# Sorted expert rows without a scaled copy, centred expert weights, and scattered results in a macaron block

## The diff under test

The gate and up weights are centred once on the chip (each weight column minus its mean over the 256 inputs, eight groups of matmuls, copied back by ScalarE and kept in `w_centred` for the second FFN). With them the experts take raw rows: the sorted gather reads the input (f1) or `x_late` (f2), a copy of the residual that the attention stores tile by tile. The inverse deviation times the router weight becomes one number per slot, `scale_of`, found by VectorE splitting the scale into three bfloat16 parts and TensorE sorting them with the one-hot matrices; SiLU takes it as its scale, the product of gate and up as its scalar. VectorE adds half the down product to the gathered raw row, and GpSimd scatters the finished tile to its tokens in `x_mid` (f1) or the output (f2); empty slots get an index out of bounds. There are eight buffers of gathered rows. The f1 residual is read back from `x_mid` in eight plain loads. ScalarE takes over the two copies of turned rows from VectorE.

```diff
+MID_LOADS = 8
 LAG = 3
 RING = 4
+HELD = 2 * RING
+PARTS = 3
...
+        x_mid = nc.dram_tensor("x_mid", [TOK, D], F32, kind="Internal").ap()
+        x_late = nc.dram_tensor("x_late", [TOK, D], F32, kind="Internal").ap()
+        w_centred = nc.dram_tensor("w_centred", [P, EXPERTS * DC * 2 * INNER], F32, kind="Internal").ap()
...
+            scale, rest = st[:, 4, :], st[:, 5, :]
+            dve.wait_ge(sem(f"scale_{tag}"), 1)
+            link(nc.vector.tensor_copy(scale_part[:, 0, :], scale))
+            link(nc.vector.tensor_tensor(rest, scale, scale_part[:, 0, :], ALU.subtract))
+            link(nc.vector.tensor_copy(scale_part[:, 1, :], rest))
+            link(nc.vector.tensor_tensor(rest, rest, scale_part[:, 1, :], ALU.subtract))
+            link(nc.vector.tensor_copy(scale_part[:, 2, :], rest))
+            for j in range(PARTS):
+                nc.vector.tensor_tensor(hot_scale[:, :, j, :], hot_hi,
+                                        scale_part[:, j, :].unsqueeze(2).to_broadcast(highs), ALU.mult) \
+                    .then_inc(sem(f"hot_scale_{tag}"), 1)
             dve.wait_ge(sem(f"tokens_{tag}"), 1)
-            parts = banks[5][:, 0:2 * SLOT_TILES].rearrange("p (a h) -> p a h", a=2)
+            parts = banks[5][:, 0:3 * SLOT_TILES].rearrange("p (a h) -> p a h", a=3)
             in_tile, ids = route_tmp(0)[:, 0:5, :], route_tmp(3)[:, 0:5, :]
             in_tile, ids = (v.rearrange("p t e -> p (t e)") for v in (in_tile, ids))
             link(nc.vector.tensor_copy(in_tile, parts[:, 1, :]))
             link(nc.vector.scalar_tensor_tensor(ids, parts[:, 0, :], float(P), in_tile, ALU.mult, ALU.add))
             nc.vector.tensor_copy(token_of[:, :], ids).then_inc(sem(f"token_of_{tag}"), 1)
+            link(nc.vector.scalar_tensor_tensor(in_tile, parts[:, 2, :], spare[:, 0:1], ids, ALU.mult, ALU.add))
+            nc.vector.tensor_scalar(token_to[:, :], in_tile, spare[:, 0:1], None, ALU.subtract) \
+                .then_inc(sem(f"token_to_{tag}"), 1)
             return u
+        def dve_slot_scales(dve, tag):
...
+            dve.wait_ge(sem(f"slot_scales_{tag}"), 1)
+            parts = banks[4][:, 0:PARTS * SLOT_TILES].rearrange("p (a h) -> p h a", a=PARTS)
+            nc.vector.tensor_reduce(scale_of[:, :], parts, AX_X, ALU.add).then_inc(sem(f"scale_of_{tag}"), 1)
...
+        def pe_slot_scales(pe, tag):
+            pe.wait_ge(sem(f"hot_scale_{tag}"), PARTS)
+            for t in range(NT):
+                last = nc.tensor.matmul(banks[4][:, 0:PARTS * SLOT_TILES], hot_lo[:, t, :],
+                                        hot_scale[:, t, :, :].rearrange("p a h -> p (a h)"),
+                                        start=(t == 0), stop=(t == NT - 1))
+            last.then_inc(sem(f"slot_scales_{tag}"), 1)
+        def pe_centre(pe, experts):
+            for e in experts:
+                if e >= 2:
+                    pe.wait_ge(sem("centred"), e - 1)
+                for c in range(DC):
+                    for d in range(DC):
+                        last = nc.tensor.matmul(banks[6 + e % 2][:, c * 2 * INNER:(c + 1) * 2 * INNER],
+                                                centre[:, int(c != d), :], gu_sb[:, e, d, :],
+                                                start=(d == 0), stop=(d == DC - 1))
+                last.then_inc(sem("centre_made"), 1)
+        def act_centre(act, experts):
+            for e in experts:
+                act.wait_ge(sem("centre_made"), e + 1)
+                nc.scalar.activation(gu_sb[:, e, :, :], banks[6 + e % 2].rearrange("p (c n) -> p c n", c=DC), ACT.Copy) \
+                    .then_inc(sem("centred"), 1)
...
-        def act_scaled_rows(act, tag):
...
-        def pool_sorted_rows(pool, tag):
-            for k in range(RING):
-                pool.wait_ge(sem(f"stored{k}_{tag}"), 16 * (NT // (2 * RING)))
+        def pool_rows(pool, tag, source, target):
+            def gather(t):
+                pool.indirect_dma_start(rows_in[:, t % HELD, :], None, source,
+                                        bass.IndirectOffsetOnAxis(ap=token_of[:, t:t + 1], axis=0)) \
+                    .then_inc(sem(f"in{t % HELD}_{tag}"), 16)
+            def scatter(t):
+                pool.wait_ge(sem(f"y_ready_{tag}"), t + 1)
+                pool.indirect_dma_start(target, bass.IndirectOffsetOnAxis(ap=token_to[:, t:t + 1], axis=0),
+                                        y_rows[:, t % RING, :], None, bounds_check=target.shape[0] - 1,
+                                        oob_is_err=False).then_inc(sem(f"y_stored{t % RING}_{tag}"), 16)
             pool.wait_ge(sem(f"token_of_{tag}"), 1)
+            for t in range(HELD):
+                gather(t)
+            pool.wait_ge(sem(f"token_to_{tag}"), 1)
             for t in range(SLOT_TILES):
-                k = t % RING
-                if t >= RING:
-                    pool.wait_ge(sem(f"in_turned_{tag}"), t - RING + 1)
-                pool.indirect_dma_start(rows_in[:, k, :], None, scaled_x[:, :],
-                                        bass.IndirectOffsetOnAxis(ap=token_of[:, t:t + 1], axis=0)) \
-                    .then_inc(sem(f"in{k}_{tag}"), 16)
+                scatter(t)
+                if t + HELD < SLOT_TILES:
+                    gather(t + HELD)
...
+            if tag == "f1":
+                pe.wait_ge(sem("centred"), EXPERTS)
             pe.wait_ge(sem(f"experts_loaded_{tag}"), 32)
...
-            def y_out(t, k):
...
+            def copy_in(t, k):
+                act.wait_ge(sem(f"in_turned_{tag}"), t + 1)
+                if old(t, 2):
+                    act.wait_ge(sem(f"gate_up_{tag}"), t - 1)
+                nc.scalar.activation(rows_t[:, k % 2, :], banks[k % 2][:, 0:D], ACT.Copy) \
+                    .then_inc(sem(f"rows_{tag}"), 1)
+            def copy_hidden(t, k):
+                act.wait_ge(sem(f"hid_turned_{tag}"), t + 1)
+                if old(t, 2):
+                    act.wait_ge(sem(f"down_{tag}"), t - 1)
+                nc.scalar.activation(hid_t[:, k % 2, :], banks[4 + k % 2][:, 0:P], ACT.Copy) \
+                    .then_inc(sem(f"hid_t_{tag}"), 1)
             def silu(t, k):
                 act.wait_ge(sem(f"gate_up_{tag}"), t + 1)
                 if old(t, 2):
                     act.wait_ge(sem(f"hid_{tag}"), t - 1)
-                nc.scalar.activation(silu_g[:, k % 2, :], banks[2 + k % 2][:, 0:INNER], ACT.Silu) \
+                nc.scalar.activation(silu_g[:, k % 2, :], banks[2 + k % 2][:, 0:INNER], ACT.Silu,
+                                     scale=scale_of[:, ds(t, 1)]) \
...
-            def store(t, k):
-                row = t * P if isinstance(t, int) else act.snap(t * P)
-                act.wait_ge(sem(f"y_ready_{tag}"), t + 1)
-                act.dma_start(sorted_y[ds(row, P), :], y_rows[:, k, :]).then_inc(sem(f"y_stored{k}_{tag}"), 16)
...
+                nc.vector.scalar_tensor_tensor(hid[:, k % 2, :], banks[2 + k % 2][:, INNER:2 * INNER],
+                                               scale_of[:, ds(t, 1)], silu_g[:, k % 2, :], ALU.mult, ALU.mult) \
+                    .then_inc(sem(f"hid_{tag}"), 1)
+            def add_rows(t, k):
+                dve.wait_ge(sem(f"down_{tag}"), t + 1)
+                if old(t, RING):
+                    r = k % RING
+                    dve.wait_ge(sem(f"y_stored{r}_{tag}"), 16 * (t // RING) if isinstance(t, int) else (t - r) * 4)
+                nc.vector.scalar_tensor_tensor(y_rows[:, k % RING, :], banks[6 + k % 2][:, 0:D], 0.5, rows_in[:, k, :],
+                                               ALU.mult, ALU.add).then_inc(sem(f"y_ready_{tag}"), 1)
...
-        def pool_gather(pool, tag):
...
+        def pool_fill_shift(pool):
+            pool.memset(shift_row.bitcast(F32), 0.0).then_inc(sem("q_fill"), 1)
+            pool.memset(shift_ones.bitcast(F32), 0.0).then_inc(sem("q_fill"), 1)
+            pool.wait_ge(sem("q_fill"), 2)
+            for a in range(2):
+                pool.memset(shift_ones[a * HD:a * HD + 1, :].bitcast(F32), 1.0).then_inc(sem("q_fill"), 1)
+        def sp_mid_loads(sp):
             for k in range(RING):
-                pool.wait_ge(sem(f"y_stored{k}_{tag}"), 16 * (SLOT_TILES // RING))
-            for t in range(NT):
-                k = t % RING
-                if t >= RING:
-                    pool.wait_ge(sem(f"ffn_added_{tag}"), t - RING + 1)
-                if tag == "f1" and t == NT // 2:
-                    pool.memset(shift_row.bitcast(F32), 0.0).then_inc(sem("q_fill"), 1)
-                    pool.memset(shift_ones.bitcast(F32), 0.0).then_inc(sem("q_fill"), 1)
-                    pool.wait_ge(sem("q_fill"), 2)
-                    for a in range(2):
-                        pool.memset(shift_ones[a * HD:a * HD + 1, :].bitcast(F32), 1.0).then_inc(sem("q_fill"), 1)
-                pool.indirect_dma_start(rows_back[:, k, :], None, sorted_y[:, :],
```

(164 more changed lines are left out.)

24 lines of the change are left out of this document (2 added, 22 removed).

## The program it belongs to

```python
def ffn(x):                                  # 8 experts, INNER 128, one expert per token
    logits = x @ gate_w.T
    sel, rw = argmax(logits), sigmoid(max(logits))
    out = 0
    for e in range(8):
        xs = x * (rw * (sel == e))[:, None]
        out += ((xs @ w_up[e].T) * silu(xs @ w_gate[e].T)) @ w_down[e].T
    return out

x = x + 0.5 * ffn(layernorm(x))              # "f1"
x = x + attention(layernorm(x))              # "att", 4 x 1024 tokens, 8 heads of 64
x = x + 0.5 * ffn(layernorm(x))              # "f2"
```

## Where the time went without the edit

| what | value |
|---|---|
| median of three runs | 1216.69 us |
| profiled execution, its own time and its span | 1218.49 us, 1216.7 us |
| busy PE, DVE, ACT, POOL, share of the span | 84%, 65%, 40%, 56% |
| mean granted TensorE clock, share of full | 0.925 |
| f1: token list cast at / first gather / first result copied | 76.74 / 78.96 / 90.98 us |
| f1: first gather back / first transpose of the attention | 155.05 / 171.29 us |
| f2: first gather / first result copied | 1089.90 / 1101.46 us |
| f2: first and last gather back begin / last addition begins | 1165.66, 1206.56 / 1210.26 us |
| indirect DMAs on GpSimd | 80 gathers and 64 gathers back |

### Profiler output for the unedited kernel

How to read it: one execution, slowest core, us unless ns; L and a number is a source line. 1 busy time by engine, 2 the same in 40 slices (tenths; PEclk the granted TensorE clock), 3 DMA queues, 4 the chain that set the end, 5 groups by cost and what they waited for, 6 DMA issues and landing times.

```text
span 1216.7 us, 17831 instructions
## 1 busy us (share of the span) xinstructions
PE 1017.7 (84%) x5480; PEld 588.0 (48%) x5481; DVE 793.2 (65%) x1211; ACT 488.8 (40%) x760; POOL 678.7 (56%) x385
## 2 busy tenths in 40 slices
PE   5839975499999989999998999999899999829920
PEld 4828842244444454444455444445454555618810
DVE  6565547757878756787874678787577662575522
ACT  1353431254544434444434444442454555263410
POOL 0025343177768717767762767765567778016555
PEclk9999957599999989999998999999999999859965
DMA  8054522100000100000010000001000200044555
GB/s 289 3 171 153 145 83 82 30 2 1 1 2 1 45 2 1 1 1 1 1 45 2 1 1 1 1 1 44 1 1 1 105 1 1 0 152 142 156 151 161
DMA packets 39484, 60.26 MB, mean 50 GB/s; under 512 B 5872, under 2 KB 33008, under 8 KB 38384
## 3 DMA queue, kind: packets, MB, share of 16 engines
q1 hardware_dynamic: 19424, 25.30, 5.9%
q0 software_dynamic: 6912, 18.88, 5.7%
q10 hardware_dynamic: 13072, 15.09, 3.5%
HBM read 30.81 MB, written 23.07 MB: 44 GB/s over the span
## 4 chain that ended last, share of the span: by engine, by line
PE 60%; DVE 10%; issue 9%; ACT 8%; POOL 8%; DMA 3%; ACTq 0%; DVEq 0%; POOLq 0%; SPq 0%
PE ps_o L928 14%; PE ps L913 9%; PE ps L560 6%; PE ps L720 5%; ACT arena_b L1120 5%; POOL arena_b L1322 5%; PE ps_x L700 4%; DVE maxes L726 4%; PE ps L916 3%; PE ps L1061 3%; POOL arena_b L675 3%; PE ps L197 2%; PE ps_x L949 2%; ACT rows_store L476 2%; PE ps L544 2%
## 5 line engine op out<-in xcount | busy, mean ns | idle before, releaser
L1322 POOL TENSOR_TENSOR arena_b<-arena_b 128x1024 f32<-128x1024 f32 x224 | 537.2, 2398 | 276.2 <-PE ps_o L928 169.5
L726 DVE TENSOR_REDUCE maxes<-ps 128x2 f32<-128x1024 f32 x256 | 311.8, 1218 | 184.8 <-PE ps L720 181.6
L1120 ACT ACTIVATE arena_b<-ps 128x1024 f32<-128x1024 f32 x256 | 255.8, 1024 | 191.0 <-PE ps L916 178.4
L928 PE MATMUL ps_o<-arena_b,latent_now 128*64 128x512 f32 x1024 | 261.6, 617 | 13.9 <-ACT arena_b L1120 5.2
L913 PE MATMUL ps<-q_split,keys_now 64*128 64x512 f32 x1536 | 224.1, 397 | 0.0
L509 POOL DMA_INDIRECT arena_b<-scaled_x,token_of x80 | 75.7, 947 | 178.5 <-issue 78.9
L913 PEld LDWEIGHTS ps<-q_split,keys_now 64*128 64x128 f32 x1536 | 147.7, 188 | 29.8 <-issue 2.4
L928 PEld LDWEIGHTS ps_o<-arena_b,latent_now 128*64 128x64 f32 x1024 | 53.1, 135 | 149.8 <-ACT arena_b L1120 132.7
L1239 DVE RECIPROCAL rows_store<-rows_store 128x256 f32<-128x256 f32 (+1 forms) x72 | 112.6, 1565 | 12.0 <-ACT rows_store L1131 12.0
L916 PE MATMUL ps<-q_shift 64*128 64x512 f32 x512 | 102.3, 394 | 0.0
L675 POOL DMA_INDIRECT arena_b<-sorted_y,slots x64 | 62.6, 978 | 67.0 <-DVE x_res L683 28.2
(11 more groups left out here) (175 smaller groups left out, 1128.3 us busy)
## 6 DMA issues: line engine op xcount, KB each, us to landing
sorted_y<-arena_b ACTq DMA_DIRECT2D x80, 128.0 KB, 1.9
scaled_x<-rows_store SPq DMA_DIRECT2D x32, 256.0 KB, 2.1
x_res<-x_in SPq DMA_DIRECT2D x4, 1024.0 KB, 13.4
keys_now<-keys_next SPq DMA_DIRECT2D x4, 1024.0 KB, 4.5
out<-x_res SPq DMA_DIRECT2D x32, 128.0 KB, 2.3
arena_a<-w_gu SPq DMA_DIRECT2D x1, 2048.0 KB, 16.1
arena_a<-w_gu ACTq DMA_DIRECT2D x1, 2048.0 KB, 7.7
arena_b<-scaled_x,token_of POOLq DMA_INDIRECT x80, 2.8
```

Source lines behind the costliest of these rows:

```text
L726: nc.vector.tensor_reduce(maxes[:, 2 * m:2 * m + 2], ps[2][:, :, :], AX_X, ALU.max) \
L928: last = nc.tensor.matmul(ps_o[h, :], latent_now[:, kt, :], src, start=(kt == 0), stop=(kt == KT - 1))
L1120: nc.scalar.activation(dst, ps_s[n % 2][:, :, :], ACT.Exp, scale=SCALE).then_inc(sem("exp_done"), 1)
L1322: nc.gpsimd.tensor_tensor(t, t, probs[kt % PROBS].rearrange("p a n -> p (a n)"), ALU.add) \
```

## Forecast, written ahead of the run

GpSimd, issuing 80 indirect transfers per FFN at 1.25 us, was taken to become the bound. 1216.7 - 15 (second FFN) + 23 (first FFN and attention) gave about 1225, plus 4 for risks: 1229 us, range 1212 to 1262.

## Timing with the edit

The kernel now needs 2.7% more time.

The kernel after takes 1249.94 us (1247.32 to 1251.18) where the one before takes 1216.64 us (1214.99 to 1220.23), eight runs each: 2.7% slower, ratio 1.0269 with a 95% interval of 1.0256 to 1.0283. The profiled execution of after took 1248.58 us with a span of 1246.8 us.

A forecast was written before the change was run, and what follows sets the result against it.

The forecast's parts named there:

- GpSimd becomes the bound of the expert stages: Expert stages: 80 indirect transfers x 1.25 = 100 us per FFN on GpSimd; TensorE's duty falls to about 65%.
- TensorE at half clock: Expert stages, a risk: TensorE would need 3.25 us a tile, more than GpSimd's 2.5; 4 us added, shared with dearer scatters.
- The second FFN's first gather 3.3 us later: Second FFN's start: tokens wait for VectorE's three products and five small ones; first gather from 1089.9 to about 1093.2 us.
- 72 transfers x 1.25 us = 90 us per FFN: Expert stages of both FFNs: after the first finished tile, 72 gathers and scatters on GpSimd take 90 us.
- First finished tile of the first FFN at 98 us: First FFN: first gather at 82 us; centring of experts 4 to 7 holds the first tile back to about 98.
- Attention begins 12.5 us behind the last scatter: After the first FFN: last scatter at 188, landed 191; two reloads and statistics, first transposes near 200.5 us.
- Attention's opening returns 6.5 us: Attention's start: VectorE loses its 24 additions, returning 6.5 us, so plus 29 becomes plus 23.
- The second FFN gives back 15 us: Second FFN: the gather stage at the end goes away; end at 1201.7 instead of 1216.7 us, minus 15.
- 1093.2 + 12 + 90 + 6: Second FFN's end: first gather at 1093.2, first finished tile 12 us later, 72 transfers 90 us, landing and end some 6.
- its sum of 1225 us: Whole kernel: 1216.7 - 15 + 23, about 1225 us, before the 4 us added for risks.
- The dearer scatter: Indirect transfers, a risk: a scatter costing a little more than a gather adds 3 to 10 us.
- The way to the other side: Scatters and gathers issue at 1.05 us apiece, 144 on the path: 29 us less, about 1200 us.

## Afterwards

### Why the direction was right and the size too small

The forecast was 1229 us, 12 us above the kernel before; measured were 1249.94 us, 33 us above. The main cause of the 33 us is GpSimd. In each FFN it issues 40 gathers and 40 scatters, 2.59 us a tile, where TensorE needs 1.63 us. With the scatters alone turned into plain stores of SyncE the kernel took 1192.88 us instead of 1249.94; with the gathers alone turned into plain loads, 1192.01 us; and the kernel before with a second gather per tile took 1295.31 us instead of 1217.59, though it has nothing else of the change. The gathers back that the change removes gave some of this back: before, those of the second FFN were issued from 1165.66 to 1207.65 us, 42 us in which nothing else ran but additions and stores.

Point by point:

- **GpSimd becomes the bound of the expert stages: right.** The idle time before its transfers was 0.30 us, and TensorE was busy for 75% of the time (30.17 of 40 us, from 125 to 165 us) at a granted clock of 1.00; the forecast had about 65%. TensorE at half clock, for which the forecast had left room, came only for moments of the first FFN's stage: the clock was 0.50 from 116 to 120 us, behind the one late gather shown below, and from 166 to 168 us, where GpSimd still waited for nobody. The Trainium skill, in "Perfetto Trace Analysis", "What 'DMA-bound' means", says that a sequencer whose track is solid with DMA slices is the bound, and that such a slice is the making of descriptors and not the moving of data. The trace agrees: a scatter's slice is 1.00 us and its data land 2.4 us after issue, with the DMA engines busy for a share of 0.31.
- **The second FFN's first gather 3.3 us later: right.** It moved from 38.88 to 42.19 us behind the attention's last addition, by three products of VectorE (4.29 us together) and five small operations ahead of the token list, less the wait for the scaled rows, for which the first gather had stood until 1089.90 us though the token list was there at 1088.0.
- **72 transfers x 1.25 us = 90 us per FFN: mis-sized.** The last scatter began 97.3 us after the first in the first FFN and 94.1 us in the second. A pair takes 2.59 us and not 2.50. At the end, where scatters only are left, GpSimd waits for finished tiles, 2 to 3 us. In the first FFN a gather issued during the 2 MB store of the centred weights took 6.05 us to land instead of 2.8; TensorE went short of rows and then ran its next tiles at a granted clock of 0.50. Together that cost 2.4 us of waits. The chain of waits, TensorE's window (PE, PEld, DVE, ACT and POOL busy us, granted clock, DMA share, GB/s) and GpSimd's timeline show it:

```profile
108.42 6.05 DMA arena_b<-x_in,token_of
116.00:120.00 4.00, 4.00 (x12) 3.19 (x11) 0.69 (x2) 0.92 (x3) 1.72 (x2) 0.50 0.21 66
119.25 1.00 POOL L534 DMA_INDIRECT x_mid<-arena_b,token_to  x1 [2.08 <-DVE arena_b L679]
```

- **First finished tile of the first FFN at 98 us: mis-sized.** Its scatter began at 101.92 us; without the centring it began at 94.84 us. So the centring costs 7.1 us at that point; the forecast had 4 (98 against 82 + 12).
- **Attention begins 12.5 us behind the last scatter: mis-sized.** It was 16.4 us. The step missed what the long gather stage had hidden: the folding of the attention's weights, a chain of TensorE and ScalarE that starts only when all tiles are finished. The chain of waits of after shows it:

```profile
210.43 1.05 PE ps L1491 x2
211.49 0.02 issue
211.51 0.38 ACT w_vo L1457
211.89 0.02 issue
211.91 1.28 ACT L332
213.19 0.01 issue
213.20 0.22 ACT st L332
```

  The variances that ScalarE's root waits for were there at 209.3 us; ScalarE came to it at 211.9, behind its last copy of a folded weight (L1457), and then loaded a table: 3.9 us. The folding ran from 196.6 to 211.5 us, and its matmul groups took 0.64 to 0.66 us up to 198.9 us and 1.11 us from there on, at a granted clock of 0.50. An estimate from these rows: at the pace of the first groups, one per 0.58 us and not per 1.04, the folding would have ended near 206 us, before the variances.
- **Attention's opening returns 6.5 us: close.** 44.3 us of delay at the first transposes were 36.0 us at the last addition, so 8.3 us. The forecast gave as the reason that VectorE loses 24 additions; no run tests that.
- **The second FFN gives back 15 us: too much.** It gave 5.9 us from the attention's last addition to the end. The first scatter came 13.8 us behind the first gather, not 12; the transfers took 94.1 us; and the span ended 9.7 us after the last scatter began, where 6 us had been allowed. The forecast's own terms, 1093.2 + 12 + 90 + 6, add up to 1201.2 and not to the 1201.7 it wrote.

Added up, the first FFN and attention were forecast at +23 and measured +36.0; the second FFN was forecast at -15 and measured -5.9. The forecast priced the new bound by its issue interval and left too little for filling and draining around it: of the 22 us between its sum of 1225 us and what was measured some 6 us are the pace itself (2 x 64 transfers x 0.045 us), the rest is stalls, the start of the first FFN, the folding and the end. The dearer scatter had been named as a risk of 3 to 10 us, and 4 us were added for it and for the clock; the other terms had no allowance. The way to the other side, transfers at 1.05 us apiece, did not appear: a transfer took 1.28 or 1.31 us with its gap.

### What to carry to other kernels

When a change removes a stage by moving its transfers under another one, count what the issuing engine has to do per tile there and compare it with the pace of that stage; two transfers that each fit can be too much together. Here an engine that was busy for only 31.66 of 62 us of the expert stage could take one indirect transfer per 1.63 us tile, not two: two take 2.5 us or more with their gaps. Look also for work that ran in the shadow of the stage that goes: here the folding of weights came onto the path.

### What the runs showed of the hardware

- A gather of 128 rows of 1 KB takes GpSimd 0.94 to 0.95 us and a gap of 0.30 us. Alternating with scatters it took 0.97 us, and the scatter with a bounds check 1.00 us; a scatter that follows another took 0.97 us. In the last stage of the kernel before, gathers back beside stores with a DMA share of 0.62, a gather took 0.94 to 1.18 us. The data of a gather landed 2.8 us after issue and of a scatter 2.4 us (medians).
- The issue of the 40 tiles by SyncE instead, as plain loads or stores of the same 128 KB, brought the 1.63 us pace back in both runs, but for one wait in each (5.90 and 6.27 us) around the 2 MB store. A gather issued during that store took 6.05 us to land in the kernel after, and 7.51 us in the run with plain stores.
- TensorE, busy 75% of the time, stayed at a granted clock of 1.00, which is 2.4 GHz, from 125 to 165 us. From 166 to 168 us it was at 0.50, behind a wait of 1.11 us before 164.46. With 33% busy (9.84 of 30 us, from 240 to 270 us) it ran at 0.50, which is 1.2 GHz. The Trainium skill, "TensorE: Matmul & The Clock Gate", "Part 1: The HAM clock gate", has a gate that follows how busy the array has lately been; the first and the last of these windows agree. The folding of weights shows that the busy share of the record isn't all of it: TensorE was busy for 5.14 of 6 us from 192 to 198 us at 1.00, then for all 6 us to 204 us at 0.58 and for 7.47 of the next 8 us at 0.50, while it did the folding's 64-row matmuls.
- The 9.7 us from the begin of the last scatter to the end of the span are not explained by its landing (2.4 us). They were 9.7 us without the centring too, and 7.8 us where the rows came by plain loads. The profile has no record in the rest, and it stays open.
